# A deformable convolution with experts on eight cores: transposes on the row halves of the array, evacuated by group

## The chip, the cores and the metric

The kernel runs on the 8 cores of one Trainium2 chip. Each core has TensorE (PE in the profile; its weight loads are listed apart as PEld), VectorE (DVE), ScalarE (ACT), GpSimd (POOL) and SyncE (SP), which only issues transfers here. The engines run their own instruction streams in order and wait for each other by semaphores. SBUF holds 128 partitions; PSUM, which TensorE writes its products to, has 8 banks of 512 float32 numbers per partition. The metric is the device time in microseconds of the slowest core; lower is better.

## The reference

One block of a "metaformer" for 8 images of 64 channels by 16 x 16 pixels, in float32. Each core takes one image.

```python
x = x + L0_conv_ref(ln_c(x), ...)      # deformable 3x3 convolution, 8 groups of 8 channels
t = to_tokens(x)
t = t + L0_ffn_ref(ln_t(t), ...)       # 16 experts of 64 -> 128 -> 64, each token takes the top two

# L0_conv_ref, per image
off  = conv2d(x, w_off, b_off)         # an offset (y, x) for each of 9 taps x 8 groups, per pixel
attn = softmax(conv2d(x, w_attn, b_attn) over the 9 taps)
samp = bilinear_sample(x, base + off)  # 4 neighbours of the shifted place, zero outside the image
out  = einsum('bgnkhw,bgkhw,ognk->bohw', samp, attn, w_out) + b_out

# L0_ffn_ref, per token
h = silu(x @ w1[e]) * (x @ w2[e]);  y = sum over e of (h @ w3[e]) * dispatch[e]
```

## The kernel before

The 256 pixels of an image are tokens, in two tiles of 128 (tile 0 and tile 1), one token a partition. A sample place is met by weights and not by a gather: the image's rows are cut into 5 overlapping windows of 4 rows, and for each token, tap and group a weight array of 4 rows by 16 columns holds (row weight) x (column weight) x (attention share). The product of that array with each window gives 5 candidates for the sample, and a predicated copy picks the one whose window holds the place.

A **unit** is one tap of one tile, with its 8 groups of channels; there are 18. Two units make a **group** n (9 of them, 0 to 8). A group goes through these steps:

- *Build* (L279 to L287): one array `wgt` of 128 tokens x (16 x 64) numbers. GpSimd builds groups 2, 3, 5, 7 and 8, VectorE the others; four buffers rotate.
- *Transposes* (L954 to L966): TensorE needs the weight arrays with their 64 numbers on the partitions. For each unit four transposes, each of 128 tokens by 128 numbers (two channel groups), go into one PSUM bank, `TR_BANK + u % 2`; the transposed array is loaded as TensorE's weights and the identity streams.
- *Evacuation* (L785 to L790): ScalarE copies the unit's bank to `wgt_t` in SBUF, one copy of 512 elements a partition. Four unit buffers rotate.
- *Window products* (L968 to L985): for each unit 4 pairs of matmuls, one for the tokens 0 to 63 and one for 64 to 127, on the column halves of the array, with the windows `win` streaming. A float32 matmul shows as two records in the trace, a transpose as one. The results of groups n and n + 2 share banks.
- *First window* (ScalarE, L775 to L783) copies the first candidate to `samp`, and *pick* (VectorE, L551 to L568) runs four predicated copies over it.

The order of the work is written out by hand, engine by engine. TensorE (L1067 to L1085) transposes group n + 1 ahead of the products of group n. ScalarE's order (L842 to L876) mixes evacuations and first windows with absolute values and ramps of the column distances (`abs_columns`, `hat_columns`), the row weights of tile 1 and its exponentials (`exponentials(1)`, L764) early on, with a table load for the expert stage at n == 4 (L872), and with the two copies of the tail of tile 0, `tail(0)` (L794) and `tail_last(0)` (L799). VectorE's order goes pick 0, softmax sums of tile 1, row weights, builds of group 4, pick 1, build of group 6, picks 2 to 6, the residual and norm of tile 0, picks 7 and 8. The tail of a tile transposes the samples (L997, L1007), multiplies them with the output weights (L1017), and the experts follow (L1047, L1062).

The waits that matter here: transposes of unit u wait for the evacuation of unit u - 2, the products of unit u for the evacuation of unit u, and the products of group n for pick n - 2:

```python
if n >= 2:
    pe.wait_ge(s_pick, (WINS - 1) * (n - 1))
for u in group_units(n):
    pe.wait_ge(s_ev, u + 1)
```

VectorE's softmax sums wait for ScalarE's exponentials (`dve.wait_ge(s_aexp, j + 1)`), and the transpose L1007 for the copy of `tail(0)` (`pe.wait_ge(s_se, 2 * j + 1)`).

Of the kernel before, what the change touches and what calls it, by code (L numbers as in the profile page):

```python
# [24 lines left out]
P = 128  # L25
# [9 lines left out]
PAIRS = G // 2  # L35
# [19 lines left out]
EVAC_BUFS = 4  # L55
# [41 lines left out]
def block_kernel(nc, x_tokens, w_pos, w_xl, positions, small, w_out, gate, gate_bias, w1, w2, w3, out):  # L97
    with ExitStack() as ctx:
# [55 lines left out]
        wgt_t = [sb(f"wgt_t{i}", [P, PAIRS, P]) for i in range(EVAC_BUFS)]  # L154
# [134 lines left out]
        def wait_build(eng, n, units):  # L289
# [7 lines left out]
            if n >= WGT_BUFS:  # L297
                eng.wait_ge(s_tr, 2 * (n - WGT_BUFS + 1))
# [449 lines left out]
        def _(act):  # L748
# [36 lines left out]
            def evacuate(u):  # L785
                act.wait_ge(s_tr, u + 1)
                if u >= EVAC_BUFS:
                    act.wait_ge(s_mm, u - EVAC_BUFS + 1)
                nc.scalar.activation(wgt_t[u % EVAC_BUFS][:], banks[:, TR_BANK + u % 2, :]  # L789
                                     .rearrange("p (a t) -> p a t", a=PAIRS), ACT.Copy).then_inc(s_ev, 1)  # L790
# [59 lines left out]
            evacuate(1)  # L850
# [4 lines left out]
            evacuate(2)  # L855
            evacuate(3)
# [3 lines left out]
            for n in range(1, GROUPS):  # L860
                if n + 1 < GROUPS:
                    evacuate(2 * n + 2)
                    if n == 6:
                        tail_last(0)
                    evacuate(2 * n + 3)
# [29 lines left out]
        def _(pe):  # L895
# [58 lines left out]
            def transposes(u):  # L954
# [5 lines left out]
                if u >= 2:  # L960
                    pe.wait_ge(s_ev, u - 1)
                for a in range(PAIRS):
                    g = G * (u % 2) + 2 * a
                    last = nc.tensor.transpose(banks[:, TR_BANK + u % 2, P * a:P * (a + 1)],  # L964
                                               wgt[n % WGT_BUFS][:, g:g + 2].rearrange("p g r w -> p (g r w)"), ident[:])
                last.then_inc(s_tr, 1)  # L966

            def window_products(n):  # L968
# [6 lines left out]
                if n >= 2:  # L975
                    pe.wait_ge(s_pick, (WINS - 1) * (n - 1))
                for u in group_units(n):
                    pe.wait_ge(s_ev, u + 1)
                    bank = MM_BANK + 2 * (n % 2) + u % 2
                    for a in range(PAIRS):  # L980
                        slots = banks[:, bank, 2 * SLOT * a:2 * SLOT * (a + 1)].rearrange("p (e x) -> p e x", e=2)
                        for half in HALVES:
                            last = nc.tensor.matmul(slots[half, :, 0:CW], wgt_t[u % EVAC_BUFS][:, a, half], win[:, a],  # L983
                                                    start=True, stop=True)
# [16 lines left out]
            def tail_last(j):  # L1001
                if OUT_BANKS[j] == TAIL_BANK:
                    pe.wait_ge(s_se, 2 * j + 1)
                else:
                    pe.wait_ge(s_tr, UNITS)
# [151 lines left out]
```

## Time and profile before

| what | value |
|---|---|
| time, median of 3 runs | 60.45 us (60.29 to 60.50) |
| time of the profiled execution | 60.47 us |
| its span on the slowest core (core 6) | 58.7 us |
| spans of the eight cores | 58.1 to 58.7 us |
| TensorE busy | 49.8 us, 85% of the span |
| VectorE busy | 42.7 us, 73% |
| ScalarE busy | 29.9 us, 51% |
| GpSimd busy | 24.6 us, 42% |

The span runs from the first to the last instruction of a core; the time is taken around the whole execution, and is 1.77 us more. A record of a matmul or a weight load in the trace is longer than its share of the engine, since successive ones overlap; the distance from one start to the next tells what one takes of the engine. An "issue" in the chain is time in which an engine waited for nothing that the profile shows.

### The profile page before, as it was taken

The numbers are of one execution on the slowest core, as the hardware profiler recorded it, in microseconds if no ns is written. First come the engines' busy times: TensorE is split into PE (matmuls) and PEld (weight loads), VectorE is DVE, ScalarE is ACT, GpSimd is POOL, SyncE is SP. The second block draws the span as 40 slices with busy tenths as digits, with TensorE's granted clock in tenths as the row PEclk, the third lists the DMA queues.
The fourth block names the chain that finished last, engine by engine and source line by source line (L and its number), as shares of the span: only waits on it lengthen the run. The fifth ranks groups of instructions, "written<-read, shape, count | busy, mean of one in ns | idle before, by whom it ended". The sixth has DMA issues, their size and how long they took to land.

```text
span 58.7 us, 2075 instructions; the slowest of 8 cores (58.1 to 58.7 us)
## 1 busy us (share of the span) xinstructions
PE 49.8 (85%) x811; PEld 42.4 (72%) x811; DVE 42.7 (73%) x154; ACT 29.9 (51%) x68; POOL 24.6 (42%) x41
## 2 busy tenths in 40 slices
PE   2999699977959999999999977999999999498300
PEld 1777399845948988988989867996897979286200
DVE  4744649998999899995452849499978998965360
ACT  0440402799999999976996351157045223423000
POOL 5249001913999895798000030011034780028600
PEclk9999999999999999999999999999999999999995
DMA  0696259989300000000000000000000000100001
GB/s 0 79 62 204 94 84 263 223 182 330 125 3 0 11 0 0 0 0 11 6 0 0 11 0 0 0 0 0 11 0 0 0 17 0 22 0 6 0 0 22
DMA packets 1554, 2.59 MB, mean 44 GB/s; under 512 B 772, under 2 KB 1160, under 8 KB 1416
## 3 DMA queue, kind: packets, MB, share of 16 engines
q1 hardware_dynamic: 1248, 2.25, 17.9%
q10 hardware_dynamic: 296, 0.21, 1.1%
q8 instruction: 6, 0.10, 0.7%
q14 instruction: 4, 0.03, 0.2%
HBM read 2.39 MB, written 0.07 MB: 42 GB/s over the span
## 4 chain that ended last, share of the span: by engine, by line
PE 35%; DVE 30%; DMA 9%; ACT 8%; issue 7%; POOL 4%; ACTq 2%; POOLq 1%; DVEq 0%
PE banks L983 17%; PE banks L964 11%; DMA wp<-in_w_pos 9%; DVE hid L685 5%; DVE samp L566 4%; DVE partial L716 3%; ACT wgt_t L789 3%; PE banks L1062 2%; POOL rstd L378 2%; PE banks L926 1%; DVE scaled L698 1%; POOL total L404 1%; DVE gdif L609 1%; PE banks L1047 1%; DVE hrow L487 1%
## 5 line engine op out<-in xcount | busy, mean ns | idle before, releaser
L566 DVE COPY_PREDICATED samp<-beyond,banks 128x128 f32<-128x128 uint32 x36 | 10.8, 302 | 4.9 <-ACT samp L781 3.9
L983 PE MATMUL banks<-win,wgt_t 128*64 128x80 f32 x288 | 11.9, 236 | 0.3 <-ACT wgt_t L789 0.3
L983 PEld LDWEIGHTS banks<-win,wgt_t 128*64 128x64 f32 x288 | 10.5, 137 | 1.8 <-issue 1.2
L964 PE MATMUL banks<-ident,wgt 128*128 128x128 f32 x72 | 9.9, 280 | 1.0 <-ACT wgt_t L789 0.7
L883 ACT ACTIVATE silu<-banks 128x512 f32<-128x512 f32 (+1 forms) x9 | 5.0, 550 | 10.8 <-PE banks L1047 9.7
L789 ACT ACTIVATE wgt_t<-banks 128x512 f32<-128x512 f32 x18 | 9.8, 590 | 1.2 <-PE banks L964 1.2
L285 POOL TENSOR_TENSOR wgt<-wrow,hcol 128x1024 f32<-128x1024 f32 x5 | 9.6, 1933 | 1.3 <-ACT hcol L824 1.1
L1047 PE MATMUL banks<-y_ch,w12s 64*128 64x128 f32 x128 | 9.6, 285 | 0.0
L964 PEld LDWEIGHTS banks<-ident,wgt 128*128 128x128 f32 x72 | 7.7, 141 | 2.2 <-POOL wgt L285 0.9
L1047 PEld LDWEIGHTS banks<-y_ch,w12s 64*128 64x128 f32 x128 | 8.1, 187 | 0.4
L899 PE MATMUL banks<-warm 128*128 128x256 bf16 x33 | 6.5, 368 | 1.1 <-DVE warm L434 1.1
L357 POOL TENSOR_TENSOR hcol<-px,cst 128x384 f32<-128x384 f32 (+1 forms) x5 | 4.3, 883 | 6.5 <-DVE px L550 4.4
L1062 PE MATMUL banks<-w3s,hid 128*64 128x64 f32 x128 | 5.7, 229 | 1.6 <-DVE hid L685 1.6
L685 DVE TENSOR_TENSOR hid<-silu,banks 128x512 f32<-128x512 f32 (+1 forms) x9 | 5.6, 622 | 1.4 <-ACT silu L883 1.4
L1062 PEld LDWEIGHTS banks<-w3s,hid 128*64 128x64 f32 x128 | 4.5, 137 | 2.9 <-DVE hid L685 2.3
L899 PEld LDWEIGHTS banks<-warm 128*128 128x128 bf16 x33 | 4.2, 133 | 2.6 <-DVE warm L434 1.1
L404 POOL TENSOR_TENSOR total<-total,scaled 128x256 f32<-128x256 f32 x4 | 2.9, 726 | 5.9 <-DVE scaled L698 5.9
L378 POOL TENSOR_TENSOR rstd<-var_eps,minus_half 128x1 f32<-128x1 f32 x2 | 1.1, 553 | 9.8 <-DVE var_eps L586 9.8
L285 DVE TENSOR_TENSOR wgt<-banks,hcol 128x512 f32<-128x512 f32 (+1 forms) x6 | 5.0, 863 | 0.1
L816 ACT ACTIVATE hcol<-hcol 128x384 f32<-128x384 f32 (+2 forms) x6 | 3.1, 518 | 3.2 <-DVE hcol L548 3.2
L781 ACT ACTIVATE samp<-banks 128x128 f32<-128x128 f32 x9 | 2.5, 276 | 2.9 <-PE banks L983 2.7
L824 ACT ACTIVATE hcol<-hcol 128x384 f32<-128x384 f32 (+2 forms) x6 | 3.1, 522 | 0.1
(105 smaller groups left out, 62.2 us busy)
## 6 DMA issues: line engine op xcount, KB each, us to landing
w12s<-in_w SPq DMA_DIRECT2D x2, 512.0 KB, 6.4
w3s<-in_w SPq DMA_DIRECT2D x1, 512.0 KB, 8.5
wxl<-in_w_xl SPq DMA_DIRECT2D x1, 360.0 KB, 5.4
wp<-in_w_pos ACTq DMA_DIRECT2D x1, 180.0 KB, 5.4
wo<-in_w_out SPq DMA_DIRECT2D x1, 160.0 KB, 7.1
x_tok<-in_x SPq DMA_DIRECT2D x1, 64.0 KB, 2.1
out_tokens<-result SPq DMA_DIRECT2D x2, 32.0 KB, 1.4
cst<-in_small ACTq DMA_DIRECT2D x1, 20.0 KB, 5.4
```

What stands on the lines that cost most here:

```text
L285: return eng.tensor_tensor(wgt[n % WGT_BUFS][:, lo:hi], row_factors(units[0], units[-1] + 1).unsqueeze(3).broadcast_to(shape), hcol[:, s, ...
L357: nc.gpsimd.tensor_tensor(hcol[:, SAMPLES * j + lo:SAMPLES * j + hi, :], px[:, j, lo:hi].unsqueeze(2).broadcast_to(shape), col_no.unsqueez ...
L404: nc.gpsimd.tensor_tensor(total[:, j], total[:, j], scaled[q % 2][:], ALU.add).then_inc(s_total, 1)
L566: nc.vector.copy_predicated(samp[:, 2 * n:2 * n + 2].rearrange("p u g c -> p (u g) c"), past[:, 2 * G * n:2 * G * (n + 1), v - 1].unsqueez ...
L685: nc.vector.tensor_tensor(hid[q % 2][:, 0:width], silu[q % 2][:, 0:width], banks[:, H2_BANK + q % 2, 0:width], ALU.mult).then_inc(s_hid, 1)
L789: nc.scalar.activation(wgt_t[u % EVAC_BUFS][:], banks[:, TR_BANK + u % 2, :] .rearrange("p (a t) -> p a t", a=PAIRS), ACT.Copy).then_inc(s ...
L883: nc.scalar.activation(silu[q % 2][:, 0:width], banks[:, H1_BANK + q % 2, 0:width], ACT.Silu).then_inc(s_silu, 1)
L899: nc.tensor.matmul(banks[:, MM_BANK, 0:2 * P], warm[:, 0:P], warm[:, 0:2 * P], start=True, stop=True)
L964: last = nc.tensor.transpose(banks[:, TR_BANK + u % 2, P * a:P * (a + 1)], wgt[n % WGT_BUFS][:, g:g + 2].rearrange("p g r w -> p (g r w)") ...
L983: last = nc.tensor.matmul(slots[half, :, 0:CW], wgt_t[u % EVAC_BUFS][:, a, half], win[:, a], start=True, stop=True)
L1047: last = nc.tensor.matmul(banks[:, bank + q % 2, P * i:P * (i + 1)], w12[rows, first + i, :], y_ch[rows, j], start=True, stop=True)
L1062: last = nc.tensor.matmul(banks[half, EO_BANK + q % 2, C * i:C * (i + 1)], hid[q % 2][:, tokens], w3s[:, first + i, :], start=True, stop=True)
```

## The change

A transpose of 128 tokens by 128 numbers becomes two: the tokens 0 to 63, on rows 0 to 63 of the array, and the tokens 64 to 127, on rows 64 to 127. Each streams 64 columns of the identity. The two halves go to different PSUM banks: bank `TR_BANK` takes the low tokens of both units of a group, `TR_BANK + 1` the high ones. So no bank is complete before the whole group is transposed, and one semaphore step tells a group and not a unit. ScalarE copies the two banks of a group one after the other, each to half of the tokens of a buffer that holds both units (runs of 64 numbers at a distance of 128); three such buffers rotate. The transposes of a group wait for both copies of the group before, and the products of a group wait for both copies of their own.

```diff
@@ -52,7 +52,7 @@
 
 WARM = (20, 5, 4, 4)
 WGT_BUFS = 4
-EVAC_BUFS = 4
+EVAC_BUFS = 3
 
 
 COL_PARTS = (((0, 2 * G), (2 * G, 6 * G), (6 * G, SAMPLES)), ((0, 3 * G), (3 * G, 6 * G), (6 * G, SAMPLES)))
@@ -151,7 +151,7 @@
 
 
         wgt = [sb(f"wgt{i}", [P, 2 * G, ROWS, W]) for i in range(WGT_BUFS)]
-        wgt_t = [sb(f"wgt_t{i}", [P, PAIRS, P]) for i in range(EVAC_BUFS)]
+        wgt_t = [sb(f"wgt_t{i}", [P, 2, PAIRS, P]) for i in range(EVAC_BUFS)]
         samp = sb("samp", [P, UNITS, G, CG])
         samp_t = sb("samp_t", [P, TILES, OSTEPS, P])
 
@@ -295,7 +295,7 @@
                 part = next(i for i, hi in enumerate(parts) if G * (k + 1) <= hi)
                 eng.wait_ge(s_hcol, len(COL_PARTS[0]) * j + part + 1)
             if n >= WGT_BUFS:
-                eng.wait_ge(s_tr, 2 * (n - WGT_BUFS + 1))
+                eng.wait_ge(s_tr, n - WGT_BUFS + 1)
 
         def expert_reads(steps):
 
@@ -782,12 +782,14 @@
                                      slots[:, :, 0:CW].rearrange("p s (c v) -> p s c v", v=WINS)[:, :, :, 0],
                                      ACT.Copy).then_inc(s_base, 1)
 
-            def evacuate(u):
-                act.wait_ge(s_tr, u + 1)
-                if u >= EVAC_BUFS:
-                    act.wait_ge(s_mm, u - EVAC_BUFS + 1)
-                nc.scalar.activation(wgt_t[u % EVAC_BUFS][:], banks[:, TR_BANK + u % 2, :]
-                                     .rearrange("p (a t) -> p a t", a=PAIRS), ACT.Copy).then_inc(s_ev, 1)
+            def evacuate(n):
+
+                act.wait_ge(s_tr, n + 1)
+                if n >= EVAC_BUFS:
+                    act.wait_ge(s_mm, 2 * (n - EVAC_BUFS + 1))
+                for h, tokens in enumerate(HALVES):
+                    nc.scalar.activation(wgt_t[n % EVAC_BUFS][:, :, :, tokens], banks[:, TR_BANK + h, :]
+                                         .rearrange("p (u a t) -> p u a t", u=2, a=PAIRS), ACT.Copy).then_inc(s_ev, 1)
 
             def tail(j):
                 act.wait_ge(s_st, 2 * j + 1)
@@ -847,22 +849,19 @@
             hat_columns(0, 1)
             copy_centres()
             evacuate(0)
-            evacuate(1)
             abs_columns(0, 2)
             hat_columns(0, 2)
             abs_columns(1, 0)
             first_window(0)
-            evacuate(2)
-            evacuate(3)
+            evacuate(1)
             hat_columns(1, 0)
             row_weights("c")
             exponentials(1)
             for n in range(1, GROUPS):
                 if n + 1 < GROUPS:
-                    evacuate(2 * n + 2)
+                    evacuate(n + 1)
                     if n == 6:
                         tail_last(0)
-                    evacuate(2 * n + 3)
                 first_window(n)
                 if n < 3:
                     abs_columns(1, n)
@@ -957,13 +956,17 @@
                 if u == 0:
                     pe.wait_ge(s_img_low, 3)
                     pe.wait_ge(s_img_up, 2)
-                if u >= 2:
-                    pe.wait_ge(s_ev, u - 1)
+                if u >= 2 and u % 2 == 0:
+                    pe.wait_ge(s_ev, u)
                 for a in range(PAIRS):
                     g = G * (u % 2) + 2 * a
-                    last = nc.tensor.transpose(banks[:, TR_BANK + u % 2, P * a:P * (a + 1)],
-                                               wgt[n % WGT_BUFS][:, g:g + 2].rearrange("p g r w -> p (g r w)"), ident[:])
-                last.then_inc(s_tr, 1)
+                    col = C * (PAIRS * (u % 2) + a)
+                    for h, tokens in enumerate(HALVES):
+                        last = nc.tensor.transpose(banks[:, TR_BANK + h, col:col + C],
+                                                   wgt[n % WGT_BUFS][tokens, g:g + 2].rearrange("p g r w -> p (g r w)"),
+                                                   ident[tokens, tokens])
+                if u % 2 == 1:
+                    last.then_inc(s_tr, 1)
 
             def window_products(n):
                 if n == 0:
@@ -974,14 +977,14 @@
                     pe.wait_ge(s_px, 2)
                 if n >= 2:
                     pe.wait_ge(s_pick, (WINS - 1) * (n - 1))
+                pe.wait_ge(s_ev, 2 * n + 2)
                 for u in group_units(n):
-                    pe.wait_ge(s_ev, u + 1)
                     bank = MM_BANK + 2 * (n % 2) + u % 2
                     for a in range(PAIRS):
                         slots = banks[:, bank, 2 * SLOT * a:2 * SLOT * (a + 1)].rearrange("p (e x) -> p e x", e=2)
                         for half in HALVES:
-                            last = nc.tensor.matmul(slots[half, :, 0:CW], wgt_t[u % EVAC_BUFS][:, a, half], win[:, a],
-                                                    start=True, stop=True)
+                            last = nc.tensor.matmul(slots[half, :, 0:CW], wgt_t[n % EVAC_BUFS][:, u % 2, a, half],
+                                                    win[:, a], start=True, stop=True)
                     last.then_inc(s_mm, 1)
 
             def tail_transposes(j):
@@ -1002,7 +1005,7 @@
                 if OUT_BANKS[j] == TAIL_BANK:
                     pe.wait_ge(s_se, 2 * j + 1)
                 else:
-                    pe.wait_ge(s_tr, UNITS)
+                    pe.wait_ge(s_tr, GROUPS)
                 u = KK * (j + 1) - 1
                 nc.tensor.transpose(banks[0:C, OUT_BANKS[j], LAST_COLS],
                                     samp[:, u].rearrange("p g c -> p (g c)"), ident[:]).then_inc(s_st, 1)
```

Two places show the order. On TensorE at the start of the sampling stage, from the last warming matmuls to the transposes of group 1 (`ident` is the identity, `s_ev` counts evacuations, `s_win` the windows, `s_wgt1` the builds of group 1), before:

```order
L899 MATMUL banks<-warm 128x256 x4
L983 MATMUL banks<-win,wgt_t0 64x2x40 [waits s_ev,s_win]
L983 MATMUL banks<-win,wgt_t0 64x2x40 x7
L983 MATMUL banks<-win,wgt_t1 64x2x40 [waits s_ev]
L983 MATMUL banks<-win,wgt_t1 64x2x40 x7
L964 MATMUL banks<-ident,wgt1 128x128 [waits s_ev,s_wgt1]
```

The products of each unit wait for the evacuation of that unit alone. The same place in the changed kernel, where L986 are the products and L965 the transposes:

```order
L898 MATMUL banks<-warm 128x256 x4
L986 MATMUL banks<-win,wgt_t0 64x2x40 [waits s_ev,s_win]
L986 MATMUL banks<-win,wgt_t0 64x2x40 x15
L965 MATMUL banks<-ident,wgt1 128x64 [waits s_ev,s_wgt1]
L965 MATMUL banks<-ident,wgt1 128x64 x7
```

The products of the second unit no longer have a wait of their own: the first product of the group waits for all of its evacuation.

On ScalarE from the table load to the first window of group 6 (`samp_t` are the transposed samples of the tail, `s_tr` counts transposes, `s_mm` products, `s_st` the tail's transposes), before:

```order
L872 ACT_TABLE_LOAD
L872 ACTIVATE silu_warm<-cst 128x1
L789 ACTIVATE wgt_t0<-banks 128x512 [waits s_mm,s_tr]
L789 ACTIVATE wgt_t1<-banks 128x512 [waits s_mm,s_tr]
L781 ACTIVATE samp<-banks 128x128 [waits s_mm]
L794 ACTIVATE samp_t<-banks 128x512 [waits s_st]
L789 ACTIVATE wgt_t2<-banks 128x512 [waits s_mm,s_tr]
L799 ACTIVATE samp_t<-banks 64x128 [waits s_st]
L789 ACTIVATE wgt_t3<-banks 128x512 [waits s_mm,s_tr]
```

Each copy of an evacuation waits for the transposes of its own unit, and the tail's last copy stands between the two of group 7. The same place in the changed kernel, where L791 are the copies of an evacuation and L801 is the tail's last copy:

```order
L871 ACT_TABLE_LOAD
L871 ACTIVATE silu_warm<-cst 128x1
L791 ACTIVATE wgt_t0<-banks 128x8x64 [waits s_mm,s_tr]
L791 ACTIVATE wgt_t0<-banks 128x8x64
L781 ACTIVATE samp<-banks 128x128 [waits s_mm]
L796 ACTIVATE samp_t<-banks 128x512 [waits s_st]
L791 ACTIVATE wgt_t1<-banks 128x8x64 [waits s_mm,s_tr]
L791 ACTIVATE wgt_t1<-banks 128x8x64
L801 ACTIVATE samp_t<-banks 64x128 [waits s_st]
```

The first copy of an evacuation carries the wait for the whole group, the second has none, and the tail's last copy stands behind both instead of between them.

## Rows read from the trace of the kernel before

**Rows 1.** Spans and granted clocks of the cores (clock as a share of full speed).

```profile
core 6: 58.7 us, clock 0.988
```

**Rows 2.** The page: chain that ended last, share of the span by line.

```profile
PE banks L983 17%; PE banks L964 11%; DMA wp<-in_w_pos 9%; DVE hid L685 5%; DVE samp L566 4%; DVE partial L716 3%; ACT wgt_t L789 3%; PE banks L1062 2%; POOL rstd L378 2%; PE banks L926 1%; DVE scaled L698 1%; POOL total L404 1%; DVE gdif L609 1%; PE banks L1047 1%; DVE hrow L487 1%
```

**Rows 3.** The chain that ended last, in order: start us, length us, what.

```profile
14.53 0.14 issue
14.66 1.33 PE banks L983 x32
...
33.66 0.13 DVE x L576
```

**Rows 4.** Timeline of TensorE: start us, length us, line, operation, shapes, count, idle time.

```profile
15.92 1.09 PE L964 MATMUL banks<-ident,wgt 128*128 128x128 f32 x8
...
24.53 1.09 PE L964 MATMUL banks<-ident,wgt 128*128 128x128 f32 x8
25.55 1.33 PE L983 MATMUL banks<-win,wgt_t 128*64 128x80 f32 x32
...
30.45 0.28 PE L1007 MATMUL banks<-ident,samp 128*64 128x128 f32 x1
30.66 1.33 PE L983 MATMUL banks<-win,wgt_t 128*64 128x80 f32 x32
...
33.52 1.33 PE L983 MATMUL banks<-win,wgt_t 128*64 128x80 f32 x32
35.51 0.33 PE L1023 MATMUL banks<-ident,y_tok 128*128 128x128 f32 x1 [0.66 <-DVE y_tok L590]
```

**Rows 5.** Timeline of VectorE, columns as in rows 4.

```profile
17.77 1.30 DVE L566 COPY_PREDICATED samp<-beyond,banks 128x128 f32<-128x128 uint32 x4
19.07 0.23 DVE L531 TENSOR_REDUCE asum<-banks 128x8 f32<-128x72 f32 x1
...
24.05 2.52 DVE L566 COPY_PREDICATED samp<-beyond,banks 128x128 f32<-128x128 uint32 x8
```

**Rows 6.** Busy us (count) of each engine in three stretches: length, PE, PEld, DVE, ACT, POOL, clock.

```profile
16.00:19.07 3.07, 2.39 (x26) 1.99 (x28) 2.83 (x10) 2.98 (x9) 3.07 (x2) 1.00 0.01 2
19.07:26.50 7.43, 7.43 (x142) 6.66 (x140) 6.95 (x23) 6.71 (x15) 6.18 (x6) 1.00 0.02 4
26.90:30.40 3.50, 3.50 (x52) 3.22 (x52) 1.68 (x6) 3.45 (x8) 0.79 (x1) 1.00 0.01 2
```

**Rows 7.** Timeline of ScalarE behind product block 4.

```profile
26.93 0.28 ACT L781 ACTIVATE samp<-banks 128x128 f32<-128x128 f32 x1 [0.62 <-PE banks L983]
27.22 1.28 ACT L872 ACT_TABLE_LOAD   x1
...
28.62 1.07 ACT L789 ACTIVATE wgt_t<-banks 128x512 f32<-128x512 f32 x2
...
29.78 0.60 ACT L794 ACTIVATE samp_t<-banks 128x512 f32<-128x512 f32 x1
```

**Rows 8.** Instructions of L964, L1047, L1062: duration ns least/median/most.

```profile
L964 PE MATMUL banks<-ident,wgt x72: 272/273/331, 12.7 to 33.3; 128*128 128x128 f32 x72
...
L1047 PE MATMUL banks<-y_ch,w12s x128: 272/272/373, 37.0 to 53.4; 64*128 64x128 f32 x128
...
L1062 PE MATMUL banks<-w3s,hid x128: 222/222/270, 39.9 to 54.8; 128*64 128x64 f32 x128
```

**Rows 9.** Timeline of TensorE late in the expert stage.

```profile
52.35 0.69 PE L1062 MATMUL banks<-w3s,hid 128*64 128x64 f32 x16
52.96 0.71 PE L1047 MATMUL banks<-y_ch,w12s 64*128 64x128 f32 x8
```

**Rows 10.** Timeline of ScalarE, first two evacuations to the exponentials of tile 1.

```profile
13.93 1.08 ACT L789 ACTIVATE wgt_t<-banks 128x512 f32<-128x512 f32 x2
...
16.61 1.09 ACT L789 ACTIVATE wgt_t<-banks 128x512 f32<-128x512 f32 x2
...
18.82 0.22 ACT L764 ACTIVATE banks<-ash 128x72 f32<-128x72 f32 x1
```

## The prediction

> **What bounds the kernel now.** I read the cores first: core 6 is the slowest, at 58.7 us and a granted clock of 0.988, so TensorE stands at its upper level of 2.4 GHz nearly throughout [rows 1]. The profiled execution took 60.47 us, 1.77 us more than that span, and the median shown is 60.45 us, so what the trace gains or loses carries over one to one. The page's chain that ended last comes next. It gives 17% of the span to the window products (L983) and 11% to the transposes (L964) [rows 2], more than to anything else, and in order of time it follows TensorE from 14.66 us to the end of product block 6 and goes from there to VectorE's residual at 33.66 and into the tail [rows 3]. By that view TensorE bounds the sampling stage, and a faster transpose would be worth its saving eight times.
>
> The timelines of the other engines correct that. I call the transposes, evacuations and products of group n transpose block n, evacuation n and product block n. Product block 4 starts at 25.55, and a transpose block takes 1.02 us from its start at 24.53 to there [rows 4]. VectorE, in the same stretch, goes from pick 0 (17.77) over the softmax sums of tile 1 (19.07) to picks 2 and 3 (24.05, 2.52 us for both), and is busy for 6.95 of the 7.43 us from the sums to their end at 26.5, with only the hand-overs between its own 23 instructions beside that [rows 5, 6]. A pick takes 1.30 us, so pick 2 ends at 24.05 + 1.30 = 25.35. Product block 4 waits for pick 2, because they share PSUM banks: it starts at 25.55, only 0.20 us later. So up to there VectorE is as late as TensorE, and a faster TensorE gains at most 0.15 us (0.20 less some 0.05 to hand over).
>
> After product block 4 ScalarE takes over. Its first window copy of block 4 (26.93), table load (27.22, 1.28 us), evacuation 6 (28.62), first window copy of block 5 and the copy of the tail's transposes (29.78 to 30.38) follow one another: it is busy 3.45 of the 3.50 us from 26.90 to 30.40 [rows 6, 7]. The single transpose L1007 waits for that last copy and stands at 30.45, product block 6 behind it at 30.66 [rows 4]. So from product block 4 on to product block 6 a faster transpose is worth nothing either: ScalarE's row is 30.38 - 26.93 = 3.45 us long whatever TensorE does. Transpose block 8 lies under a wait as well: product block 7 ends at 33.52 + 1.33 = 34.85, and TensorE then idles until VectorE's normalised tokens let L1023 start at 35.51 [rows 4].
>
> **The change part by part.**
>
> *The transposes.* A transpose block is eight 128-column transposes now: the first waits 331 - 273 = 58 ns for its weights, seven more follow in (1.09 - 0.058 - 0.273) / 7 = 0.108 us each [rows 4, 8]. It becomes eight pairs on the two row halves, each streaming 64 columns against 128 columns of weights. No row of before shows such a pair; three rows lie near. Products on column halves with 64 columns of both (L1062) take 16 in 0.69 us, eight pairs, with 270 - 222 = 48 ns ahead: (0.69 - 0.048 - 0.222) / 7 = 0.060 us a pair. Products on the row halves with 128 columns of both (L1047) take 8 in 0.71 with 373 - 272 = 101 ns ahead: (0.71 - 0.101 - 0.272) / 3 = 0.112 us a pair, so the row halves do run side by side [rows 8, 9]. What decides is whether 128 columns of weights slow the pair. They take 101 ns ahead of the first L1047, but 58 ns ahead of the first transpose, about what 64 columns take in L1062. I take 0.060, since both the columns streamed and the time of the weights then answer to L1062. The bounds are 0.060 and 0.112, and 2 x 0.060 = 0.12 if the halves do not run side by side.
>
> By the Trainium skill ("TensorE: Matmul & The Clock Gate", LDWEIGHTS) a weight load takes its columns over 1.2 GHz whatever the rows, so 107 ns for 128 columns of either half. That would put the pair near L1047's 0.112, and the time at that of the third rival below. The 58 ns of the transposes' first weights in this trace disagree.
>
> At 0.060 a block's last start stands 0.058 + 7 x 0.060 = 0.48 us behind its first, in place of 0.81. The hand-over to the next block is last start to first: 0.20 us after a transpose now (24.53 + 1.09 - 0.273 = 25.35, then 25.55), and 0.15 after a 64-column matmul (52.35 + 0.69 - 0.222 = 52.82, then 52.96) [rows 4, 9]. A block shrinks from 1.02 to 0.63 us.
>
> *The evacuation by group.* It still is two copies of 512 elements a partition, 1.08 us a pair [rows 10]; the strided write I cost at nothing, as the other rows on ScalarE with 512 elements (L794, 0.60 us) lie at the same [rows 7]. But both copies now need the whole transpose block, and a product block needs both copies. This adds a wait at the start. Evacuation 0 runs from 13.93 to 15.01, bound by ScalarE itself [rows 10]. Product block 0 starts now at 14.66, 0.13 behind the first copy's end at 14.53 [rows 3]; afterwards it starts at 15.01 + 0.13 = 15.14: 0.48 us late. TensorE has only the warming matmuls ahead of it, so nothing fills that.
>
> What is queued behind: transpose block 1 starts at 15.92 + 0.48 = 16.40, and is wholly done at 16.40 + 0.48 + 0.222 = 17.10. Evacuation 1, which starts at 16.61 now with half the block done, starts at 17.13: 0.52 us late. ScalarE is in order and has no idle time behind it (2.98 us busy of 3.07) until the exponentials of tile 1, at 18.82 now, which so come at 19.34 and end at 19.56 [rows 6, 10]. VectorE's sums wait for them. They start at 19.07 now, 0.03 behind the exponentials and right as pick 0 ends (17.77 + 1.30), so there is no slack: they start at 19.59, and everything on VectorE to pick 3 is 0.52 us late [rows 5]. Pick 2 ends at 25.35 + 0.52 = 25.87, and product block 4 starts at 25.92, 0.37 us late. On the way TensorE's own path (evacuation 2 to 4, product blocks 1 to 3, each 0.2 to 0.35 us late) stays ahead of VectorE by the same rows.
>
> From there ScalarE's row of 3.45 us is shifted whole: its last copy ends at 30.38 + 0.37 = 30.75. Evacuation 6 is done at 28.62 + 1.07 + 0.37 = 30.06, transpose block 7 has its last start at 30.11 + 0.48 = 30.59, and hands over at 30.74 [rows 7]. The two meet: L1007 starts 0.07 behind the last copy as now, at 30.82, and product block 6 0.21 behind it at 31.03, in place of 30.66: 0.37 us late.
>
> *Order and rotation.* The tail's copy L799 on ScalarE moves behind both copies of evacuation 7. They start when transpose block 7 is done (30.59 + 0.25) and end at about 31.9, L799 at 32.2. Product block 6 ends at 31.03 + 1.33 = 32.36, and the tail's convolution stands behind it; VectorE takes its result only after pick 6 (33.66 now), so this costs nothing [rows 3, 4]. Three buffers by group hold more units than four by unit did, and wgt buffers are let go by group: the builds on GpSimd that need them are done long before. The 72 matmuls more on TensorE are the second halves, and lie in the pairs.
>
> **Sum.** 60.47 + 0.37 = 60.84, against the median 60.82: I forecast 60.8 us. Behind product block 6 the chain of picks, residual and tail is the same work, and shifts whole. The pair's bounds go in twice, at evacuation 1 and at transpose block 7: at 0.085 a pair each block is 0.18 longer, and the loss is 0.37 + 0.18 + some 0.1, so 61.1 us.
>
> **Rivals.**
> - *TensorE bounds the stage, as the chain says; faster.* Seven blocks at 1.02 - 0.63 = 0.39 would take 2.7 us off, less the 0.48 at the start: 58.2 us. For it: 28% of the chain. Against it: pick 2's end at 25.35, and ScalarE's row without idle time. It decides only if product block 4 starts ahead of 25.40. Even with no delay on VectorE the gain is 0.15 us, 60.3, which counts as the same.
> - *The start's wait is absorbed; the same.* If evacuation 1 or the exponentials came less late than by 0.52, product block 4 would be late by that less: at 0.3 us late it is 0.16, and the time 60.6. For it: the hand-overs are estimates of 0.03 to 0.13. Against: the exponentials end at 18.82 + 0.22 = 19.04 now, and the sums start at 19.07.
> - *The weights of the halves bind the pair; much slower.* At 0.112 a pair a transpose block lasts 0.058 + 7 x 0.112 + 0.15 = 0.99, so TensorE gains nothing, while evacuation n+1 starts only behind it. Transposes, copies and transposes then alternate: 0.84 + 0.22 + 0.03 for the block, 1.08 for the copies, 0.05 back, 2.2 us a group with the window copies and column work of groups 1 and 2 between, as 2.28 now. Evacuation 1 starts at 17.49, 0.88 late; carried on through groups 2 to 4 (0.1 more each) product block 4 is some 1.2 late, and transpose block 7 adds 0.3: 60.47 + 1.5 = 62.0 us. With the halves one behind the other, 0.12, it is 62.2.
>
> **How the numbers follow.** About 0.3% (0.18 us) is what a measurement of this kernel tells from no change. The forecast has 0.62, with its own range from 60.6 to 61.1; pairs between the bounds (61.1 to 61.7) 0.08; the third rival 0.11; the absorbed wait, or one that is offset, 0.14; TensorE as the bound 0.05. Faster is then 0.05, the same 0.16 (the absorbed wait and a little of the forecast's low end), slower 0.79. The range from 60.5 to 62.0 takes in the pair's upper bound and leaves out what is faster and half of the absorbed wait.
>
> **What would show it.** Right: product block 0 at 15.1 and not 14.66; a transpose block of 16 in 0.058 + 0.42 + 0.22 = 0.70 us; an idle half microsecond on VectorE ahead of the sums, which start at 19.6 and wait for ScalarE; product block 4 at 25.9, behind pick 2; ScalarE without idle time from there to the tail's copy; product block 6 at 31.0; everything behind it 0.37 us later. Wrong: a transpose block of 1.0 us (the pair), sums at 19.1 (the start's wait), or product block 4 ahead of 25.4 (the bound).

## The result: slower by 0.8%, and at times by more, through the clock

| what | before | after |
|---|---|---|
| median of 7 executions | 60.45 us (60.29 to 60.68) | 61.99 us (60.86 to 63.97) |
| profiled execution | 60.47 us | 60.93 us |
| its span (core 6; core 2) | 58.7 us | 59.1 us |
| TensorE busy | 49.8 us (85%) | 46.5 us (79%) |

The ratio after to before is 1.0078, with a 95% interval of 1.0046 to 1.0109. It is taken over the three executions of after in which no core's clock fell (60.86, 60.93 and 61.01 us); in each of the other four one to three cores had a mean granted clock of 0.90 to 0.97, which is a finding of its own below.

The profiled execution of after belongs to the three. On its slowest core the sampling stage reads so on TensorE (columns as in [rows 4]; L965 are the transposes, L986 the products, L1010 and L1026 what L1007 and L1023 were before):

```profile
13.62 0.61 PE L898 MATMUL banks<-warm 128*128 128x256 bf16 x4
15.12 1.33 PE L986 MATMUL banks<-win,wgt_t 128*64 128x80 f32 x32 [0.89 <-ACT wgt_t L791]
16.38 0.71 PE L965 MATMUL banks<-ident,wgt 64*128 64x64 f32 x16
18.36 0.72 PE L965 MATMUL banks<-ident,wgt 64*128 64x64 f32 x16 [1.27 <-ACT wgt_t L791]
...
25.92 1.33 PE L986 MATMUL banks<-win,wgt_t 128*64 128x80 f32 x32
...
30.20 0.71 PE L965 MATMUL banks<-ident,wgt 64*128 64x64 f32 x16 [0.47 <-ACT wgt_t L791]
30.84 0.30 PE L1010 MATMUL banks<-ident,samp 128*64 128x128 f32 x1
31.07 1.33 PE L986 MATMUL banks<-win,wgt_t 128*64 128x80 f32 x32
...
35.91 0.33 PE L1026 MATMUL banks<-ident,y_tok 128*128 128x128 f32 x1 [0.98 <-DVE y_tok L590]
```

A transpose block takes 0.71 us instead of 1.09, and TensorE spends what it saves in waiting for ScalarE. Product block 0 starts at 15.12 instead of 14.66 [rows 3], product block 4 at 25.92 instead of 25.55, product block 6 at 31.07 instead of 30.66, and the first transpose of the residual's tokens at 35.91 instead of 35.51 [rows 4]: 0.46, 0.37, 0.41 and 0.40 us late.

ScalarE in the same execution, the evacuation of group 1 and the exponentials, then the row behind product block 4:

```profile
17.13 1.09 ACT L791 ACTIVATE wgt_t<-banks 128x512 f32<-128x512 f32 x2 [0.37 <-PE banks L965]
...
19.34 0.22 ACT L764 ACTIVATE banks<-ash 128x72 f32<-128x72 f32 x1
...
27.59 1.28 ACT L871 ACT_TABLE_LOAD   x1
...
28.99 1.06 ACT L791 ACTIVATE wgt_t<-banks 128x512 f32<-128x512 f32 x2
...
30.10 0.61 ACT L796 ACTIVATE samp_t<-banks 128x512 f32<-128x512 f32 x1
```

And VectorE from pick 0 to picks 2 and 3:

```profile
17.75 1.30 DVE L566 COPY_PREDICATED samp<-beyond,banks 128x128 f32<-128x128 uint32 x4
19.59 0.23 DVE L531 TENSOR_REDUCE asum<-banks 128x8 f32<-128x72 f32 x1 [0.54 <-ACT banks L764]
...
24.56 2.51 DVE L566 COPY_PREDICATED samp<-beyond,banks 128x128 f32<-128x128 uint32 x8
```

The exponentials come at 19.34 instead of 18.82 [rows 10], and VectorE's sums idle 0.54 us for them, where they began right behind pick 0 before [rows 5]. The chain that ended last shows how the delay travels behind that: pick 2 releases product block 4, ScalarE's row follows, and evacuation 6 releases transpose block 7 ahead of L1010 and product block 6 (start us, length us, what):

```profile
25.56 0.31 DVE samp L566
25.87 0.04 issue
25.92 1.35 PE banks L986 x32
...
29.08 0.98 ACT wgt_t L791 x2
30.06 0.14 issue
30.20 0.71 PE banks L965 x16
30.91 0.23 PE banks L1010
31.14 1.28 PE banks L986 x32
```

As a whole the chain has changed hands. By engine it was before

```profile
PE 35%; DVE 30%; DMA 9%; ACT 8%; issue 7%; POOL 4%; ACTq 2%; POOLq 1%; DVEq 0%
```

and by engine and by line it is now

```profile
DVE 39%; PE 17%; ACT 16%; DMA 9%; issue 8%; POOL 4%; ACTq 2%; POOLq 1%; DVEq 0%
DMA wp<-in_w_pos 9%; PE banks L986 9%; DVE samp L566 7%; ACT wgt_t L791 5%; DVE hid L685 4%; DVE wgt L285 4%; DVE partial L716 3%; PE banks L965 2%; PE banks L1065 2%; ACT L871 2%; POOL rstd L378 2%; ACT hcol L826 2%; PE banks L925 1%; DVE scaled L698 1%; ACT hrow L773 1%
```

The transposes had 11% and the products 17% [rows 2]; they have 2% and 9%. What TensorE lost in the chain went to VectorE (30% to 39%, its picks 4% to 7%) and to ScalarE (8% to 16%, the evacuations 3% to 5%).

### The profile page after: what moved, and what is told of

It is laid out like the page before. It is cut to its first block, busy times and chain, and to the rows that moved or that the text cites. A ratio compares the mean times of both kernels' runs of the same rounds, so it can differ in the third digit from the quotient of the medians.

```text
span 59.1 us, 2203 instructions; the slowest of 8 cores (58.3 to 59.1 us)
## 1 busy us (share of the span) xinstructions
PE 46.5 (79%) x883; PEld 39.6 (67%) x883; DVE 42.7 (72%) x154; ACT 29.9 (51%) x68; POOL 24.6 (42%) x41
## 3 DMA queue, kind: packets, MB, share of 16 engines
q1 hardware_dynamic: 1248, 2.25, 17.5%
## 4 chain that ended last, share of the span: by engine, by line
DVE 39%; PE 17%; ACT 16%; DMA 9%; issue 8%; POOL 4%; ACTq 2%; POOLq 1%; DVEq 0%
DMA wp<-in_w_pos 9%; PE banks L986 9%; DVE samp L566 7%; ACT wgt_t L791 5%; DVE hid L685 4%; DVE wgt L285 4%; DVE partial L716 3%; PE banks L965 2%; PE banks L1065 2%; ACT L871 2%; POOL rstd L378 2%; ACT hcol L826 2%; PE banks L925 1%; DVE scaled L698 1%; ACT hrow L773 1%
## 5 line engine op out<-in xcount | busy, mean ns | idle before, releaser
L986 PE MATMUL banks<-win,wgt_t 128*64 128x80 f32 x288 | 12.0, 236 | 1.1 <-ACT wgt_t L791 0.9
L986 PEld LDWEIGHTS banks<-win,wgt_t 128*64 128x64 f32 x288 | 10.5, 137 | 2.1 <-issue 1.1
L791 ACT ACTIVATE wgt_t<-banks 128x512 f32<-128x512 f32 x18 | 9.7, 590 | 2.2 <-PE banks L965 2.2
L965 PE MATMUL banks<-ident,wgt 64*128 64x64 f32 x144 | 6.6, 228 | 2.9 <-ACT wgt_t L791 2.3
L965 PEld LDWEIGHTS banks<-ident,wgt 64*128 64x128 f32 x144 | 5.4, 138 | 4.3 <-issue 1.8
L898 PE MATMUL banks<-warm 128*128 128x256 bf16 x33 | 5.9, 343 | 1.1 <-DVE warm L434 1.1
```

The lines of the kernel that those rows point to most:

```text
L791: nc.scalar.activation(wgt_t[n % EVAC_BUFS][:, :, :, tokens], banks[:, TR_BANK + h, :] .rearrange("p (u a t) -> p u a t", u=2, a=PAIRS), A ...
L898: nc.tensor.matmul(banks[:, MM_BANK, 0:2 * P], warm[:, 0:P], warm[:, 0:2 * P], start=True, stop=True)
L965: last = nc.tensor.transpose(banks[:, TR_BANK + h, col:col + C], wgt[n % WGT_BUFS][tokens, g:g + 2].rearrange("p g r w -> p (g r w)"), ide ...
L986: last = nc.tensor.matmul(slots[half, :, 0:CW], wgt_t[n % EVAC_BUFS][:, u % 2, a, half], win[:, a], start=True, stop=True)
```

## The experiments

Theory A is the prediction's: the wait of product block 0 for the whole evacuation of group 0 costs 0.4 to 0.5 us at the start, the chain ScalarE to VectorE carries it to product block 4, and ScalarE's row carries it on to product block 6. Its rival B puts the loss late, into the waits of the last groups. Each ratio below is to runs of the kernel before on the same chip; the medians of before were 60.24 us for e1 to e4, 60.47 for e5 to e8 and 60.29 for e9 to e12.

**e1, group 0 transposed whole and evacuated by unit, the other groups as in the change.**

```diff
+                if n == 0:
+                    for u in range(2):
+                        act.wait_ge(s_tr, u + 1)
+                        nc.scalar.activation(wgt_t[0][:, u], banks[:, TR_BANK + u, :]
...
-                pe.wait_ge(s_ev, 2 * n + 2)
+                if n > 0:
+                    pe.wait_ge(s_ev, 2 * n + 2)
...
+                    if n == 0:
+                        pe.wait_ge(s_ev, u + 1)
```

> The changed kernel with group 0 alone done as before: whole transposes of 128 tokens, each unit's bank evacuated by itself, each unit's products waiting for their own evacuation. Theory A (the loss begins at product block 0, which waits for both copies of evacuation 0, and is handed on over evacuation 1 and the exponentials to VectorE's sums, and from pick 2 to product block 4): product block 0 back at 14.6 to 14.7 us, sums at 19.1 in place of 19.59, product block 4 at 25.4 to 25.5 in place of 25.92, product block 6 at 30.5 to 30.6 in place of 31.07; time about 60.45 us, ratio to the kernel before 0.997 to 1.003. Theory B (the loss arises late: transpose block 7 waits for the whole of evacuation 6 behind the table load, and the single transpose L1007 now needs a hand-over of its own): nothing to be had at the start, time 60.9, ratio 1.007.

(Not shown: group 0's transposes and the semaphore counts that go with it.)

Measured: 60.30 us, ratio 1.0007 [0.9988, 1.0025]. The whole loss is gone once group 0 alone is handed over by unit, so it is made at the start; B falls. (e1 changes the transposes of group 0 along with the wait; e8 below changes the wait alone.) But nothing is won either, although eight of nine groups still have the short transposes.

**e2, the exponentials of tile 1 right behind evacuation 1**, ahead of the column ramp and the row weights:

```diff
             evacuate(1)
+            exponentials(1)
             hat_columns(1, 0)
             row_weights("c")
-            exponentials(1)
```

> The changed kernel with the exponentials of tile 1 on ScalarE right behind evacuation 1, ahead of the column ramp and the two steps of the row weights. Theory A: the sums start at pick 0's end again, at 19.05 in place of 19.59, pick 2 ends at 25.35, and product block 4 is then held by the transposes ahead of it, at about 25.7 in place of 25.92; product block 6 some 0.2 to 0.3 us earlier than 31.07; time about 60.7, ratio 1.002 to 1.005. If VectorE's sums are not the link (theory B): product block 4 stays at 25.9, time 60.9, ratio 1.007.

**e3, the table load of the expert stage moved behind the first window of group 6**, and so out of ScalarE's row ahead of evacuation 6:

```diff
-                if n == 4:
+                if n == 6:
```

> The changed kernel with the table load of ScalarE behind the first window of group 6 in place of group 4. Both theories have the load between product block 4 and evacuation 6; what differs is how much. Theory A: product block 4 unchanged at 25.92, evacuation 6 at about 27.9, transpose block 7 no longer waiting, product block 6 held by the copy of the tail's transposes at 30.7 to 30.8, so 0.25 to 0.4 us gained of the 0.45 lost: time 60.5 to 60.7, ratio 1.001 to 1.004. Theory B (all of the loss arises there): the whole loss is gone, and more, since transpose block 7 is 0.3 shorter: 60.2 to 60.4, ratio at or under 0.999. If ScalarE's row is not on the path: 60.9.

Measured: e2 61.63 us, ratio 1.0140 [1.0096, 1.0184]; e3 61.30 us, 1.0163 [1.0130, 1.0196]. Both missed, and both theories expected less. The cores show why. In the profiled execution of e3:

```profile
core 2: 60.1 us, clock 0.937
...
core 4: 57.7 us, clock 0.987
```

Cores with a clock over 0.97 had a median span of 58.1 us in e3 and 58.4 in e2, against 58.7 in after. Some 0.2 us of that is the chip, as the kernel before took 60.24 us there and 60.45 beside after; the rest, some 0.4 and 0.1 us, points to the gains that A expected, which single cores with a low clock hide. e6 and e10 test it. On core 2 TensorE's timeline reads

```profile
12.99 0.61 PE L898 MATMUL banks<-warm 128*128 128x256 bf16 x4
14.49 2.04 PE L986 MATMUL banks<-win,wgt_t 128*64 128x80 f32 x32 [0.89 <-ACT wgt_t L791]
16.46 1.12 PE L965 MATMUL banks<-ident,wgt 64*128 64x64 f32 x16
```

and the same core by stretches (length, busy us of PE, PEld, DVE, ACT, POOL, the granted clock, DMA share, GB/s):

```profile
14.50:14.75 0.25, 0.25 (x7) 0.25 (x9) 0.25 (x1) 0.25 (x1) 0.25 (x1) 1.00 0.39 96
14.75:15.00 0.25, 0.25 (x13) 0.25 (x11) 0.25 (x3) 0.22 (x2) 0.25 (x1) 0.83 0.29 45
15.00:21.25 6.25, 4.98 (x76) 4.53 (x74) 4.18 (x18) 4.44 (x11) 4.64 (x4) 0.50 0.03 8
```

The clock falls from 2.4 to 1.2 GHz just after product block 0 has begun, behind 0.89 us in which TensorE stood idle; product block 0 then takes 2.04 us and a transpose block 1.12. In the four low cores of this execution the fall lies between 14.5 and 15.0 us, 0.1 to 0.4 us behind the start of product block 0. Up to there e2, e3 and after are one program; of their 152 cores (19 executions) 29 had a clock of 0.97 or less, and of 136 of before, beside e1 to e4, none. That is a third theory, C: the longer idle time ahead of product block 0 makes the clock fall.

Two observations keep C from being that simple. TensorE idles longer, 1.27 us, ahead of transpose block 2 (18.36 above), and no core of any profiled execution loses its clock there. And in one of the twelve executions of e1, with TensorE's start as before (0.31 us idle), all four cores of one die had a mean clock of 0.92 to 0.94, at spans of 58.3 to 58.9 us; no trace shows where.

**e4, by group, but with whole transposes** (128 tokens, a bank for each unit):

```diff
-                    for h, tokens in enumerate(HALVES):
-                        last = nc.tensor.transpose(banks[:, TR_BANK + h, col:col + C],
-                                                   wgt[n % WGT_BUFS][tokens, g:g + 2].rearrange("p g r w -> p (g r w)"),
-                                                   ident[tokens, tokens])
+                    last = nc.tensor.transpose(banks[:, TR_BANK + u % 2, P * a:P * (a + 1)],
+                                               wgt[n % WGT_BUFS][:, g:g + 2].rearrange("p g r w -> p (g r w)"), ident[:])
```

> The changed kernel with whole transposes of 128 tokens again (one bank a unit), still evacuated by group: the evacuation part of the change without the row halves. Theory A: a transpose block is 1.09 us long again, 0.38 more than 0.71, and lies in a row with the copies (transposes, both copies, transposes), so the groups stand some 2.3 us apart behind a late start: product block 4 at about 26.9, product block 6 at about 32.3, time 61.9, ratio 1.02 to 1.028. So the row halves are worth a microsecond once the evacuation goes by group. Rival C (the row halves are worth nothing, since TensorE is hidden anyway): the same as the changed kernel, 60.9.

(Not shown: ScalarE's two copies, which take one unit's bank each again.)

Measured: 61.82 us, ratio 1.0265 [1.0241, 1.0289], as A expected. ScalarE waits for the whole block ahead of evacuation 1:

```profile
17.36 1.08 ACT L791 ACTIVATE wgt_t<-banks 128x512 f32<-128x512 f32 x2 [0.74 <-PE banks L963]
```

0.74 us where after waits 0.37. This is the third rival's mechanism made real, and its price, put at 62.0 us, was right: 1.0265 x 60.45 = 62.05. The shorter transposes win back some 1.1 us of the 1.6 that evacuation by group costs without them.

**e5, the changed kernel with ten warm-ups in place of four ahead of product block 0** (matmuls whose result nothing reads):

```diff
-WARM = (20, 5, 4, 4)
+WARM = (20, 5, 4, 10)
```

> The changed kernel with ten warm-up matmuls instead of four ahead of product block 0 (they write a bank that product block 0 overwrites, and nothing reads them). Theory C: the stretches at the lower granted clock that single cores of the changed kernel show begin at 14 to 15 us, where TensorE stands idle 0.89 us ahead of product block 0 (before: 0.31); six more warm-ups cover about 0.65 us of that idle time and leave product block 0 where it is. Then hardly a core is under a mean clock of 0.97 (so far 29 of 152 cores of kernels with this head were, 0 of 136 of the kernel before), and the median falls from 61.5 to 62.0 us to 60.7 to 61.0 us, ratio 1.005 to 1.011. Rival D: the lower clock comes from the row-half transposes themselves or from chance: every sixth core or so is still under 0.97, median 61.3 to 62.0 us.

Measured: 60.85 us, ratio 1.0057 [1.0027, 1.0087], no core of 56 at 0.97 or less. TensorE there:

```profile
13.71 1.27 PE L898 MATMUL banks<-warm 128*128 128x256 bf16 x10
15.21 1.33 PE L986 MATMUL banks<-win,wgt_t 128*64 128x80 f32 x32 [0.23 <-ACT wgt_t L791]
```

Product block 0 stands 1.50 us behind the first warm-up, as in after (15.12 - 13.62); only the idle time is filled, and no core is low, as C expected and D did not. One rival is left: e5 to e8 ran on another chip than e2 and e3, and the changed kernel with its four warm-ups was not run there.

**e6, e5 with the table load late, as in e3.**

> The changed kernel with the silu table load at group 6 instead of group 4, as in e3, and ten warm-ups ahead of product block 0 instead of four. Theory A (the late loss of about 0.4 us of the changed kernel comes through ScalarE's row, and taking the 1.28 us table load out of that row gives it back) with C: 60.2 to 60.5 us, ratio 1.000 to 1.004; e3's cores with a mean clock over 0.97 already had a median span of 58.1 us against 58.7 of the changed kernel. Theory B (the late loss does not come through ScalarE's row): as the changed kernel with more warm-ups, 60.7 to 61.0 us. If D holds instead of C: 61.1 to 61.6 us as in e3.

Measured: 60.54 us, ratio 1.0019 [0.9999, 1.0039], 0 of 96 cores low. With the clock held, e3's edit gives 0.31 us against e5 on the same chip, as A expected of e3 (0.25 to 0.4); the ratio lies in the range expected of e6, the time 0.04 us above it. TensorE behind product block 5:

```profile
28.94 0.66 PE L1000 MATMUL banks<-ident,samp 128*128 128x128 f32 x4
29.53 0.71 PE L965 MATMUL banks<-ident,wgt 64*128 64x64 f32 x16
30.29 0.30 PE L1010 MATMUL banks<-ident,samp 128*64 128x128 f32 x1
30.52 1.33 PE L986 MATMUL banks<-win,wgt_t 128*64 128x80 f32 x32
```

The idle 0.47 us ahead of transpose block 7 (30.20 in after) is gone. From product block 4 (25.78 here) to product block 6 it is 4.74 us; before it was 30.66 - 25.55 = 5.11, in after 5.15. Of the two transpose blocks between them one now counts with its 0.38 us; what the other saves goes into the wait of L1010 for the tail's copy.

**e7, e1 and the late table load together.**

> e1 (group 0 transposed whole and evacuated by unit, the others in row halves by group) with the silu table load at group 6 instead of 4. Theory A: group 0 by unit gives back the start (e1: ratio 1.0007), and the table load was the one thing left on ScalarE's row ahead of evacuation 6 and the tail's copy; without it transpose block 7 and what follows come 0.4 to 0.5 us earlier than before: 59.7 to 60.1 us, ratio 0.992 to 0.998. Theory B (ScalarE's row does not set the end of the sampling stage): 60.2 to 60.4 us as e1. Of C: product block 0 starts after 0.31 us idle as before, so no more cores at a low clock than in e1.

Measured: 60.06 us, ratio 0.9935 [0.9911, 0.9960]: faster than both kernels. Its TensorE starts as before and runs the late stretch as e6:

```profile
14.57 1.33 PE L1002 MATMUL banks<-win,wgt_t 128*64 128x80 f32 x32 [0.31 <-ACT wgt_t L790]
...
25.37 1.33 PE L1002 MATMUL banks<-win,wgt_t 128*64 128x80 f32 x32
...
30.11 1.33 PE L1002 MATMUL banks<-win,wgt_t 128*64 128x80 f32 x32
```

**e8, the kernel before with nothing but the group's wait at product block 0:**

```diff
-                    pe.wait_ge(s_ev, u + 1)
+                    pe.wait_ge(s_ev, 2 if n == 0 else u + 1)
```

> The kernel before (whole transposes, evacuated by unit) with one wait changed: product block 0 waits for both evacuations of group 0 instead of the first. Theory A: most of the changed kernel's loss is this wait, product block 0 at 15.0 to 15.2 us instead of 14.66 and the chain behind it as much later, in part taken up again where VectorE is late: 60.45 to 60.75 us on this chip, ratio 1.003 to 1.008. Theory B (the start is made up again by the slack of the stage, the loss arises late): 60.1 to 60.35 us, ratio 0.998 to 1.002. Of C: TensorE idles 0.7 to 0.8 us ahead of product block 0 here too, but its transposes are whole as in e4, which showed no core under 0.97; so none or few here.

Measured: 60.70 us, ratio 1.0054 [1.0027, 1.0081], 0 of 96 cores low. One wait, 0.33 us: most of the change's loss. TensorE's start:

```profile
15.04 1.33 PE L983 MATMUL banks<-win,wgt_t 128*64 128x80 f32 x32 [0.81 <-ACT wgt_t L789]
```

**e9, the kernel before with the late table load alone** (the diff of e3).

> The kernel before with the silu table load at group 6 instead of group 4, nothing else. It asks whether e7's gain (ratio 0.9935) is the table load's alone. Theory A: in the kernel before TensorE is never late for ScalarE's row there (transpose block 7 and product block 6 start in TensorE's own order), so the move gives nothing: ratio 0.998 to 1.002, and e7's gain needs the shorter transposes. Rival E: the table load held up the kernel before as well, and the row halves give nothing: ratio 0.992 to 0.996.

Measured: 60.29 us, ratio 0.9994 [0.9977, 1.0011]. ScalarE's evacuation 6 is free to start at 27.50 instead of 28.62, and TensorE starts L1007 and product block 6 where it did:

```profile
30.45 0.28 PE L1007 MATMUL banks<-ident,samp 128*64 128x128 f32 x1
30.66 1.33 PE L983 MATMUL banks<-win,wgt_t 128*64 128x80 f32 x32
```

In the kernel before TensorE's own order and ScalarE's row end together there, so neither alone gives anything; E falls, and e7's gain needs the row halves.

**e10, e6 with the exponentials first, as in e2.**

> e6 (table load late, ten warm-ups) with the exponentials of tile 1 right behind evacuation 1 on ScalarE, as in e2. Theory A: the later evacuation 1 made VectorE wait 0.54 us for the exponentials; with them first that wait is gone (e2: VectorE's sums 0.6 us earlier), and with the clock held and the table load out of the way about 0.2 to 0.4 us of it reaches the end: ratio 0.995 to 0.999, against e6's 1.0019. Rival F: product block 1 and what is behind it wait for evacuation 2 or for the warm start of group 0 in any case, and the VectorE gain is hidden: as e6, 1.000 to 1.004.

Measured: 60.17 us, ratio 0.9978 [0.9962, 0.9995], as A expected. VectorE:

```profile
17.55 1.30 DVE L566 COPY_PREDICATED samp<-beyond,banks 128x128 f32<-128x128 uint32 x4
18.75 0.23 DVE L531 TENSOR_REDUCE asum<-banks 128x8 f32<-128x72 f32 x1
```

The wait of 0.54 us for the exponentials is gone, and 0.41% (0.25 us) reaches the end, by the ratios, as e6 ran on another chip. F falls.

**e11, the changed kernel with five warm-ups in place of four.**

> The changed kernel with five warm-ups ahead of product block 0 instead of four: TensorE's idle time there is then about 0.78 us instead of 0.89, and so less than the 0.81 to 0.83 us of the kernels with whole transposes and a group's wait (e4, e8: 0 of 144 cores under a mean clock of 0.97). It tells which of two things the low clock needs. Theory C1 (the idle time alone): no core or almost none is under 0.97, median 60.7 to 61.0 us. Theory C2 (the row-half transposes in the block before weigh as well): some cores of some executions are still under 0.97, though fewer than the 29 of 152 so far, and the median lies between 60.9 and 61.8 us.

Measured: 60.71 us, ratio 1.0063 [1.0041, 1.0085], 0 of 48 cores low, with 0.78 us idle ahead of product block 0. By the rate so far (29 of 152) about nine low cores were due, if this chip behaves as those of after, e2 and e3. So row-half transposes with 0.78 us idle do not bring the clock down here. Whole transposes with 0.80 to 0.83 us idle did not either (e4, on the chip of e2 and e3, and e8: 0 of 144 cores). What is shown is that low single cores came only where row halves and 0.89 us idle stood together, and that e5 and e11, with less idle time, had none. That the idle time alone is the cause is not shown: the changed kernel with its four warm-ups was not run on the chips of e5 and e11, and whole transposes were not run with 0.89 us idle.

**e12, e7 with the exponentials first.**

> e7 (group 0 by unit, table load late) with the exponentials of tile 1 right behind evacuation 1. Theory A: with group 0 by unit evacuation 1 is as early as in the kernel before and the wait of VectorE for the exponentials is short, so the move gives little or, by 0.2 us more work ahead of the next actions on ScalarE, nothing: 0.992 to 0.996, as e7's 0.9935. Rival G: VectorE's sums set the start of the next picks here too, and each 0.1 us comes through: 0.987 to 0.991.

Measured: 59.88 us, ratio 0.9944 [0.9923, 0.9965], the same as e7's. With group 0 by unit VectorE does not wait for the exponentials (in e1 its sums start at 18.96 behind pick 0, without idle time), and the move has nothing to give. G falls.

## Why the prediction was right, and where it missed

- *The start.* Product block 0 at 15.14 was forecast, 15.12 measured; evacuation 1 at 17.13 and the exponentials at 19.34 came as forecast, and the sums at 19.59 with VectorE idle ahead of them. e8 makes this wait alone and loses 0.33 us, e1 takes it away and loses nothing: shown.
- *The pair.* At 0.060 us a pair a block of 16 was to take 0.70 us; it took 0.71. The records give 274 - 223 = 51 ns ahead, and (0.71 - 0.051 - 0.223) / 7 = 0.062 us a pair. The choice between 0.060 and 0.112, by the row with the same streamed columns, held.
- *VectorE at product block 4, ScalarE from there.* Product block 4 came at 25.92, behind pick 2. That it agrees to the hundredth is luck: pick 0, which the change leaves alone, stands at 17.75 in this trace and at 17.77 in the other [rows 5]. That ScalarE's row passes the delay on is shown by e6, which empties the row and gets 0.31 us back. The rival in which TensorE bounds the stage falls with e1: eight groups of shorter transposes, ratio 1.0007.
- *The step that missed: the hand-over to transpose block 7.* I gave it 0.05 us behind evacuation 6, although product block 0 stood 0.13 behind its evacuation [rows 3]. Evacuation 6 ends at 28.99 + 1.06 = 30.05 and the block starts at 30.20, 0.15 later. So L1010 waited for the block and not, as forecast, for the tail's copy, and product block 6 came at 31.07 instead of 31.03. That and 0.05 around the span are the difference between 60.84 and 60.93 us.
- *The step that was not there: the clock.* The prediction saw that TensorE would stand idle ahead of product block 0 and priced that as time, 0.48 us. It took the granted clock of before for given. In four of seven executions one to three cores lost the upper clock for a time; these executions took 1 to 3 us longer and made the median 61.99 where 60.8 was forecast. That 61.99 still lies within 60.5 to 62.0 is luck: the upper end was set for a slower pair, which did not come. e5 and e11 point to the idle time; how far they show it stands at e11.

## What to carry to other kernels

A faster step gains nothing while the engines beside it are as late: look for the row that ends with it (here ScalarE's, with a table load that could go elsewhere), and free both together. Coarser hand-over is paid where the pipeline starts, so keep the first group fine and the others coarse; e7 does so and is 0.65% faster than the kernel before. When a change lengthens an idle gap of TensorE, look at the granted clock of every core and every execution, not only at the profiled one, and try warm-ups in the gap: with them no core was low here.

## What the runs showed of the hardware that was not expected

- Single cores can fall to 1.2 GHz for several us while others stay at 2.4 GHz: in e3 core 2 from 15.0 to past 21.25 us, core 4 not at all, with the same program and the same 0.89 us idle. In one execution of after core 6 alone had a mean clock of 0.897, the other seven 0.98 or more. By the Trainium skill ("TensorE: Matmul & The Clock Gate", Part 1: The HAM clock gate) the low clock is the state after idleness and activity brings the upper one. The traces agree in that the fall comes behind idle time, that no core was low with more warm-ups in it (e5, e6, e10, e11: 0 of 296 cores), and that on core 3 of e3 the clock, 0.53 from 17.5 to 18.0 us, is 1.00 from 18 to 19 us, after product block 0 and transpose block 1 had followed each other without idle time. The 1.27 us of idle time ahead of transpose block 2, though, cost no profiled core its clock.
- Two 64-row halves with 128 columns of weights each run at 0.062 us a pair when 64 columns stream. The Trainium skill's rule that the prediction weighed ("TensorE: Matmul & The Clock Gate", LDWEIGHTS: columns over 1.2 GHz, whatever the rows) gives an estimate of 107 ns for such a load; here a pair, with both loads, takes less, and the measurement decides. The pace went with the columns that stream: 0.060 us a pair for 64 columns of weights and 64 streamed (L1062), 0.062 for 128 and 64, 0.112 for 128 and 128 (L1047).
